# One TensorE signal per routed tile in a fused scan and mixture-of-experts kernel

## What was changed

TensorE's separate signals (transposes done, gate done, up done, down done) become one counter, r_pe, raised once per routed tile behind the last up matmul of tile j. That one signal stands for the down product of tile j-3, the transposes of j+2 and gate and up of j. The first signal follows the transposes of tiles 0 and 1. The down product is now issued at the head of iteration j for tile j-3, and no longer at the end of iteration j for tile j-2; DVE's result of a tile moves one iteration later too. In the shared expert one signal per half block (behind up) replaces one behind gate and one behind up. The ring of expert registers grows from 3 to 5.

```diff
+        BEHIND = 3
+        def turned(j):
+            return max(j, 1)
+        def gated(j):
+            return j + 2
+        def downed(j):
+            return j + BEHIND + 2
...
             def shared_gate_up(b):
...
-                        mm(o, w_split[:, 1, kind, 0, f], n2T_hi[:, tok], start=False, stop=True).then_inc(done, 1)
+                        last = mm(o, w_split[:, 1, kind, 0, f], n2T_hi[:, tok], start=False, stop=True)
+                    last.then_inc(s_gu, 1)
...
             transpose_tile(0)
-            transpose_tile(1)
+            transpose_tile(1).then_inc(r_pe, 1)
...
             for j in range(TILES):
+                if j == BEHIND:
+                    pe.wait_ge(s_late, MIDDLE)
+                if j >= BEHIND:
+                    routed_down(j - BEHIND)
                 if j + 2 < TILES:
                     transpose_tile(j + 2)
-                routed_gate_up(j)
-                if j == 0:
-                    pe.wait_ge(s_late, MIDDLE)
-                if j >= 2:
-                    routed_down(j - 2)
+                routed_gate_up(j).then_inc(r_pe, 1)
                 if j + 1 < TILES:
                     load_expert(j + 1)
 
+            for j in range(TILES - BEHIND, TILES - 1):
+                routed_down(j).then_inc(r_pe, 1)
             for b in range(FIRST, BLOCKS):
                 if b == FIRST:
                     pe.wait_ge(r_silu, TILES)
-                    routed_down(TILES - 2)
                     pe.wait_ge(r_hid, TILES)
                 shared_gate_up(b)
                 if b == FIRST:
-                    routed_down(TILES - 1)
+                    routed_down(TILES - 1).then_inc(r_pe, 1)
...
             def shared_silu(s, c):
-                act.wait_ge(s_g, s + 1)
+                act.wait_ge(s_gu, s + 1)
...
             def tile_hi(j):
-                act.wait_ge(s_xt, j + 1)
-                after(act, r_u, j - XTRING + 1)
+                act.wait_ge(r_pe, turned(j))
...
             def routed_silu(j):
-                act.wait_ge(r_g, j + 1)
+                act.wait_ge(r_pe, gated(j))
...
             def tile_lo(j):
                 dve.wait_ge(s_xh, j + 1)
-                after(dve, r_u, j - XTRING + 1)
+                dve.wait_ge(r_pe, turned(j))
...
             def routed_hidden(j):
-                dve.wait_ge(r_u, j + 1)
+                dve.wait_ge(r_pe, max(gated(j), downed(j - 4)))
                 dve.wait_ge(r_silu, j + 1)
-                after(dve, r_o, j - 3)
...
             def routed_result(j):
-                dve.wait_ge(r_o, j + 1)
+                dve.wait_ge(r_pe, downed(j))
...
             for j in range(-2, TILES):
+                if j >= BEHIND:
+                    routed_result(j - BEHIND)
                 if j + 2 < TILES:
                     tile_lo(j + 2)
-                if j >= 2:
-                    routed_result(j - 2)
                 if j >= 0:
                     routed_hidden(j)
 
-            routed_result(TILES - 2)
-            routed_result(TILES - 1)
+            for j in range(TILES - BEHIND, TILES):
+                routed_result(j)
```

More of the change, by code:

```diff
@@ L227, in block_kernel @@
         s_count, s_map = sem("expert_counts_ready"), sem("tile_map_steps")
-        s_g, s_u, s_silu, s_hid = sem("sh_gate"), sem("sh_up"), sem("sh_silu"), sem("sh_hidden")
+        s_gu, s_silu, s_hid = sem("sh_gate_up"), sem("sh_silu"), sem("sh_hidden")
         s_o, s_base = sem("sh_down"), sem("sh_base")
@@ L232, in block_kernel @@
         s_xin = [sem(f"tile_loaded{k}") for k in range(XRING)]
-        s_xt, s_xh, s_xl = sem("tile_transposed"), sem("tile_hi"), sem("tile_lo")
-        r_g, r_u, r_silu, r_hid = sem("ro_gate"), sem("ro_up"), sem("ro_silu"), sem("ro_hidden")
-        r_o, r_out = sem("ro_down"), sem("result_ready")
+        s_xh, s_xl = sem("tile_hi"), sem("tile_lo")
+        r_pe, r_silu, r_hid = sem("ro_group"), sem("ro_silu"), sem("ro_hidden")
+        r_out = sem("result_ready")
         s_stored = [sem(f"result_stored{k}") for k in range(XRING)]
         MAP = 24
+        BEHIND = 3
[5 more added lines that the diff above has]
+            return j + BEHIND + 2
         def block_of(b):
@@ L382, in shared_gate_up @@
                     f = slice(P * c, P * (c + 1))
-                    for kind, banks, used, done in ((0, gate_bank, s_silu, s_g), (1, up_bank, s_hid, s_u)):
+                    for kind, banks, used in ((0, gate_bank, s_silu), (1, up_bank, s_hid)):
                         after(pe, used, b * FC + (c - FC + 1))
@@ L405, in transpose_tile @@
                 after(pe, s_xl, j - 1)
+                last = None
                 for s in range(halves(j)):
                     last = nc.tensor.transpose(tile_bank[j % 2][:, P * s:P * (s + 1)], x_in[j % XRING][:, s, D:2 * D], identity)
-                last.then_inc(s_xt, 1)
+                return last
             w_flat = w_split[:].rearrange("p h k e f -> p (h k e f)")
-            expert_reg = [nc.tensor.alloc_register(f"expert{k}") for k in range(3)]
+            expert_reg = [nc.tensor.alloc_register(f"expert{k}") for k in range(BEHIND + 2)]
             def load_expert(j):
-                nc.tensor.reg_load(expert_reg[j % 3], tile_weights[0:1, j:j + 1])
+                nc.tensor.reg_load(expert_reg[j % (BEHIND + 2)], tile_weights[0:1, j:j + 1])
             def down_of(j, c):
@@ L419, in expert @@
             def expert(j):
-                return nc.tensor.snap(expert_reg[j % 3], min_val=0, max_val=E * F)
+                return nc.tensor.snap(expert_reg[j % (BEHIND + 2)], min_val=0, max_val=E * F)
             def w_of(kind, e, part, c):
@@ L429, in routed_gate_up @@
                 e = expert(j)
-                for kind, banks, used, done in ((0, gate_bank, r_silu, r_g), (1, up_bank, r_hid, r_u)):
+                for kind, banks, used in ((0, gate_bank, r_silu), (1, up_bank, r_hid)):
                     after(pe, used, j - 1)
@@ L436, in routed_gate_up @@
                         last = mm(o, w_of(kind, e, 1, c), xT_hi[k][:, 0:w], start=False, stop=True)
-                    last.then_inc(done, 1)
+                return last
             def routed_down(j):
@@ L446, in routed_down @@
                         last = mm(o, hid[j % 4][:, slot], down_of(j, c), start=(c == 0), stop=(c == FC - 1))
-                last.then_inc(r_o, 1)
+                return last
             pe.wait_ge(s_const, 16)
@@ L914, in shared_hidden @@
             def shared_hidden(s, c, b):
-                dve.wait_ge(s_u, s + 1)
+                dve.wait_ge(s_gu, s + 1)
                 dve.wait_ge(s_silu, s + 1)
@@ L1023, in _ @@
                     if t == 2 and b + 2 < FIRST:
-                        pool.wait_ge(s_u, (b + 3) * FC)
+                        pool.wait_ge(s_gu, (b + 3) * FC)
                     scatter_row(block_of(b) * BT + t, s_scattered[t])
```

## The program it belongs to

```python
x = x + scan_layer(layernorm(x))              # diagonal linear recurrence, state 64
n = layernorm(x).reshape(-1, 128)
shared = (silu(n @ Sg.T) * (n @ Su.T)) @ Sd.T  # F = 256
logits = n @ gate_w.T                          # E = 8 experts
top_id = argmax(logits, -1)
score = sigmoid(max(logits, -1))
for e in range(8):
    xe = where(top_id == e, n * score, 0)
    routed += (silu(xe @ Wg[e].T) * (xe @ Wu[e].T)) @ Wd[e].T
out = x + shared + routed
```

## Baseline

| what | value |
|---|---|
| time, median of 3 runs | 302.53 us (301.9 to 304.5) |
| the profiled execution: time, span | 304.56 us, 302.5 us |
| PE busy, share of span | 242.1 us, 80% |
| DVE busy | 185.1 us, 61% |
| ACT busy | 169.0 us, 56% |
| POOL busy | 143.9 us, 48% |
| POOL scatter of results to the output (L1031) | 71 at 0.97 us |
| mean granted TensorE clock | 0.913 |

### Its profile

How to read it: one execution, slowest core, us unless ns; L and a number is a source line. 1 busy time by engine, 2 the same in 40 slices (tenths; PEclk the granted TensorE clock), 3 DMA queues, 4 the chain that set the end, 5 groups by cost and what they waited for, 6 DMA issues and landing times.

```text
span 302.5 us, 6183 instructions
## 1 busy us (share of the span) xinstructions
PE 242.1 (80%) x1891; PEld 184.7 (61%) x1891; DVE 185.1 (61%) x594; ACT 169.0 (56%) x411; POOL 143.9 (48%) x148
## 2 busy tenths in 40 slices
PE   0776959768796399995999718999999999998930
PEld 0355636446465157663767506999999999975720
DVE  4799967899986756559684103556555556543400
ACT  2927798896885741321223328777767666642410
POOL 1000000037775004776787600577777777777570
PEclk9998778999799579999799955999999999999995
DMA  7999000002222001328512366055464644311193
GB/s 237 400 325 397 3 0 3 0 33 107 102 104 89 2 0 37 109 108 274 193 72 107 109 199 231 29 161 161 126 196 143 175 131 124 105 50 54 30 157 47
DMA packets 23806, 37.30 MB, mean 123 GB/s; under 512 B 3648, under 2 KB 15808, under 8 KB 23216
## 3 DMA queue, kind: packets, MB, share of 16 engines
q1 hardware_dynamic: 15264, 22.03, 23.8%
q0 software_dynamic: 8512, 14.89, 16.9%
HBM read 22.03 MB, written 19.20 MB: 136 GB/s over the span
## 4 chain that ended last, share of the span: by engine, by line
PE 34%; issue 19%; POOL 16%; DVE 13%; ACT 11%; DMA 3%; SPq 0%; POOLq 0%; ACTq 0%
POOL table L990 13%; PE bank L446 11%; PE bank L434 6%; PE bank L436 5%; PE bank L435 5%; ACT n L539 4%; PE bank L407 3%; POOL out L1038 3%; ACT rows L553 3%; DVE stats L681 2%; DVE stats L712 2%; ACT w_split L571 2%; DVE h L701 1%; DVE rows L708 1%; DMA rows<-in_x 1%
## 5 line engine op out<-in xcount | busy, mean ns | idle before, releaser
L990 POOL DMA_INDIRECT table<-rows,place x64 | 66.0, 1032 | 88.0 <-DVE place L770 46.5
L1031 POOL DMA_INDIRECT out<-w_full x51 | 49.4, 969 | 34.1 <-DVE w_full L966 19.2
L599 ACT ACTIVATE n1T<-bank,g_scale 128x512 f32<-128x512 f32 x32 | 22.0, 687 | 46.6 <-PE bank L388 40.5
L434 PE MATMUL bank<-xT_hi,w_split 128*128 128x256 f16 (+1 forms) x156 | 41.9, 271 | 0.2
L436 PE MATMUL bank<-xT_hi,w_split 128*128 128x256 f16 (+1 forms) x156 | 41.9, 271 | 0.0
L435 PE MATMUL bank<-xT_lo,w_split 128*128 128x256 f16 (+1 forms) x156 | 41.8, 270 | 0.0
L446 PE MATMUL bank<-w_full,hid 128*128 x284 | 38.5, 277 | 0.1
L446 PEld LDWEIGHTS bank<-w_full,hid 128*128 128x128 f32 x284 | 34.8, 192 | 1.4 <-issue 0.2
L918 DVE SCALAR_TENSOR_TENSOR hid<-bank,h_scale,n1T 128x512 f32<-128x512 f32 x32 | 23.5, 747 | 18.6 <-ACT n1T L599 13.1
L400 PEld LDWEIGHTS bank<-w_full,hid 128*128 128x128 f32 x256 | 31.8, 197 | 2.1 <-issue 0.3
L400 PE MATMUL bank<-w_full,hid 128*128 128x128 f32 x256 | 31.9, 280 | 0.0
(11 more groups left out here) (136 smaller groups left out, 440.9 us busy)
## 6 DMA issues: line engine op xcount, KB each, us to landing
w_full<-table SPq DMA_DIRECT2D x24, 264.0 KB, 3.3
rows<-in_x SPq DMA_DIRECT2D x8, 512.0 KB, 7.6
w_full<-in_weights SPq DMA_DIRECT2D x3, 1152.0 KB, 11.6
table<-in_pads SPq DMA_DIRECT2D x1, 2112.0 KB, 8.6
table<-in_pads SPq DMA_DIRECT2D x8, 264.0 KB
x_ring<-table SPq DMA_DIRECT2D x8, 264.0 KB, 3.2
out<-rows POOLq DMA_DIRECT2D x6, 256.0 KB, 6.7
table<-rows,place POOLq DMA_INDIRECT x64, 2.4
```

The lines of the kernel that those rows point to most:

```text
L434: mm(o, w_of(kind, e, 0, c), xT_hi[k][:, 0:w], start=True, stop=False)
L990: g.indirect_dma_start(table[:, :], bass.IndirectOffsetOnAxis(ap=place[:, i:i + 1], axis=0), rows[:, i, :], None).then_inc(done, 16)
L1031: g.indirect_dma_start(out[:, :], bass.IndirectOffsetOnAxis(ap=x_in[k][:, s, 2 * D:2 * D + 1].bitcast(I32), axis=0), x_in[k][:, s, 0:D], N ...
```

## Forecast, written ahead of the run

The prediction took POOL's gapless scatters to bound the routed stage, so the first scatter's start sets the end. Its terms, 1.53 + 0.2 + 0.3 = 2.0 us later, led to 304.5 us, range 303.0 to 306.2.

## On the chip

The kernel now needs 0.72% more time.

The changed kernel took 305.90 us in the median of 20 runs (304.03 to 307.35), the kernel before 303.55 us beside it. The ratio is 1.0072, 95% interval 1.0051 to 1.0092: 2.2 us slower (1.5 to 2.8). The two medians themselves lie 2.35 us apart. The profiled execution took 307.35 us, span 305.4 us; the one of before 304.56 us, span 302.5 us.

What follows compares the result with a forecast made beforehand.

Steps and rivals of the forecast that it cites:

- POOL, and not TensorE, bounds the routed stage: Routed stage: POOL needs 2.55 us a whole tile in scatters, TensorE 2.42 us, so POOL falls behind and is never starved.
- fewer signals, if they save TensorE anything, save it off the path: TensorE in the routed stage: any saving from fewer signals leaves the end unchanged; no size given.
- three terms: Start of POOL's first scatter: delays of 1.53, 0.2 and 0.3 us, sum 2.0 us, all carried to the end.
- The result's signal now comes with the gate and up matmuls of tile 3: Result of tile 0: released behind tile 3's gate and up instead of its own down product, 1.53 us later.
- On DVE the result now stands behind the product of tile 2: DVE, first result: it follows tile 2's product, which waits for a later SiLU; estimated 0.2 us.
- At the ramp: Start of the routed stage: tile 0's high part now waits for tile 1's transposes, about 0.3 us.
- TensorE's own end has several us to spare: End of the kernel: TensorE's end has several us of room, so the first scatter's start sets the end.
- the way to a clear slowdown: Routed tiles: ACT and DVE 0.15 us over 2.55 us in 32 tiles add 4.8 us; over 1% slower: chance 0.19.
- the shared blocks' later SiLU is hidden: Shared expert: the later SiLU is hidden behind TensorE's other work; no size given.

## Review

### Why the prediction was right, and which of its steps were not

The main cause of the measured 2.2 us (305.90 against 303.55 us; ratio 1.0072, 1.0051 to 1.0092): POOL's 71 scatters of results run back to back, one each 1.27 us, and the change lets the first of them start later, 194.19 instead of 191.79 us in the profiled executions. With only the first scatter held until the second result was there, and every other signal as before, the kernel took 305.81 us (ratio 1.0067, 1.0039 to 1.0096). With the changed kernel's result released behind its own down product again, and all the other signals still merged, it took 304.06 us (ratio 1.0001, 0.9968 to 1.0034).

Point by point:

- The prediction said that POOL, and not TensorE, bounds the routed stage, as a whole tile of 256 tokens costs it 2.55 us in scatters and TensorE 2.42 us. Right. From first scatter to first add it was 92.96 to 93.13 us in six kernels, whatever TensorE did. With a third of the gate and up matmuls left out from tile 4 on, the time was 304.10 us (ratio 1.0001, 0.9965 to 1.0036).
- It said that fewer signals, if they save TensorE anything, save it off the path. The time follows that, but no saving is seen: ten tiles of steady TensorE work took 24.22 us before and 24.22 us after. The Trainium skill, "TensorE: Matmul & The Clock Gate", section "The cost: per-tile semaphore tail", says of packed matmuls that each increment adds some 26 ns to the tail, one after the other. An estimate from that figure for three signals fewer would be 0.08 us of a 2.42 us tile; the measured tile did not get shorter, so such a tail, if there is one here, did not hold up the matmuls that followed.
- It sized the shift of the first result by three terms, and all three are in the traces. The result's signal now comes with the gate and up matmuls of tile 3: 1.53 us said, 1.54 us measured. On DVE the result now stands behind the product of tile 2: 0.2 us said, 0.30 us measured. At the ramp, the start of the routed stage, the first high part waits for the second tile's transposes: 0.3 us said, 0.37 us measured (first transposes to first gate matmul 2.61 us before, 2.98 us in the changed kernel). The sum is 2.21 us where 2.0 was said. The remaining 0.2 us of the 2.40 us between the two profiled executions was there at the first transposes already. In the run with the down product's own signal the ramp's 0.37 us is there too (2.98 us), but its matmuls became short earlier, behind 13 and not 21, and that hid it; the interval of its time, 0.9968 to 1.0034, leaves room for it. That a ramp wait alone moves the end was not run.
- Its figure, 304.5 us, lies 1.4 us under the measured 305.90. Of this 1.0 us is no step of the argument but its starting point, the 302.53 us of three runs of the kernel before, whose median over 20 runs was 303.55 us; from there the same sum gives 305.6 us.
- It said that TensorE's own end has several us to spare. Wrong, and this did not matter only because POOL moved late and not early. In the kernel before ACT's last shared result ended at 290.37 us, and the sixth of the adds (284.92 to 292.87 us, 1.33 us each) starts near 291.6, 1.2 us behind it. In the execution where only the shared signals were merged and POOL was 2 us earlier, the sixth add did wait, 0.67 us, and started 1.06 us behind the end of ACT's last result. If that 1.06 us is needed everywhere (an estimate from this one row), the kernel before had 0.2 us to spare. TensorE's end is not independent either: with only POOL's first scatter held, ACT's last shared result started at 291.42 instead of 289.77 us, and between 184 and 276 us ACT waited 16.0 + 5.6 us for loads against 7.1 + 3.6 us. A tile's slot is loaded again only when the tile twelve before it is stored, so TensorE follows POOL round that ring: from the first scatter to the start of ACT's last shared result it was 97.3 to 98.7 us in all six kernels.
- It named as the way to a clear slowdown that ACT and DVE, released at one point per tile, push a tile over 2.55 us. They did not do so lastingly: between two scatters of POOL there are 0.30 or 0.31 us throughout. DVE did wait more often for the SiLU (21.8 us in all, in waits of at most 0.8 us), nearly always inside a period that TensorE sets. Two tiles took TensorE 2.80 and 2.73 us (down products at 222.05 and 224.85, 251.59 and 254.32), where no tile of the kernel before took more than 2.43 us up to 255 us; POOL was far enough behind not to notice.
- It said that the shared blocks' later SiLU is hidden. With only the shared expert's signals merged the kernel took 304.12 us (ratio 1.0005, 0.9973 to 1.0036): nothing seen, but up to 0.4% is not excluded.

The idle time ahead of the adds needs one more word. The last scatter of the kernel before ends at 281.90 us in the profile and the adds start 3.02 us later; the row names ACT's late result as the releaser, yet the same 3.0 us stand there in every kernel, wherever ACT was. The Trainium skill, "Perfetto Trace Analysis", section "DMA Instruction — SWDGE (GPSIMD)", puts the end of such a row where the last descriptor has been generated, not where the data has landed. The traces agree with this: the code waits there for the stores, and the 3.0 us between the end of the last scatter's row and the first add are the same in all six kernels.

### What to carry to other kernels

Before signals are merged, find the engine whose rows follow one another without a gap and ask what releases its first piece of work; what a signal there comes late is paid once, at the end (2.42 us of delay at POOL cost a ratio of 1.0067), while later signals elsewhere cost nothing that the times could show. Busy shares hide this: POOL was busy 48% of the span and TensorE 80%, and POOL was the limit of the stage. If signals are to be merged all the same, leave the one that starts the saturated engine alone: with the down product's own signal kept, the rest of the merge cost nothing that the times could show (ratio 1.0001, 0.9968 to 1.0034), and it also gained nothing.

### What the runs showed of the hardware

Three completion signals fewer on its fp16 and fp32 matmuls did not shorten TensorE's tile in this kernel: 2.42 us a tile with four signals or with one, ten tiles 24.22 us in both. An indirect scatter of 128 rows of 128 floats cost POOL 0.97 us and another 0.30 us before the next, for all 71 and in all six kernels, and the add that waits for the last one's completion started 3.0 us from the end of its row. TensorE stood idle for 8.82 us before the first routed transposes of the kernel before and was busy from its first gate matmul on. The granted clock was 0.50 (its level of 1.2 GHz) from 183.3 to 188.0 us and 1.00 (2.4 GHz) from 188.5 to 192.0 us, and the matmuls went from 0.42 to 0.27 us each. That rise came behind 21 matmuls there and behind 13 to 21 in the others; as between two executions whose TensorE program is the same (21 and 17 matmuls), it moved the first down product by 0.43 us against the first gate matmul. The four kernels with untouched ramp signals took 10.73 to 11.19 us from first transposes to first scatter, the hold taken off where there was one, so an effect of a few tenths of a us on this path is not to be read from that total in one trace; the part ahead of the first gate matmul (2.61 to 2.72 us in these four, 2.98 us in the two others) does show it.
